# The third row tile of each expert in a capacity-limited expert stage works on 308 rows in place of 384

## The chip, the cores and the metric

The kernel is one program on one core of a Trainium2 chip. The metric is the device time of the whole program in microseconds (us), taken as the median of several runs. The profile is one further execution of the same program.

## The reference, cut to what matters

The program is a stack of two layers; the first layer's feed-forward part is a mixture of 8 experts with a capacity. Every token (T = 4096, width D = 256) goes to its K = 2 best experts; each expert takes at most C of them, in order, and drops the rest:

```python
C = int(round(K * T * CAP_RATIO / E))            # 1075 rows of one expert
buf = zeros((E, C + 1, D)).at[e_ord, pos].add(x_disp)[:, :C]
h = gelu(einsum('ecd,edh->ech', buf, W1) + b1, approximate=False)   # D = 256 -> H = 1024
y = einsum('ech,ehd->ecd', h, W2) + b2                              # H = 1024 -> D = 256
out = einsum('tk,tkd->td', cw, y_tk)             # weighted sum of a token's two experts
```

The other stages are: a modulation table, a Mamba-like mixer, two routings, a correlation attention, and a second mixture of experts without a capacity.

## The kernel before

The stages run one after the other, with a barrier of all engines between them. The stage concerned is `experts_by_place`. Each expert has a fixed place of ROUNDS0 = 3 tiles with R = TS0 = 384 row slots each (SB = 3 blocks of P = 128), 1152 slots for the 1075 rows it may take. So the third tile of each expert holds at most 1075 - 768 = 307 rows in use; the remaining slots of its third block are filled by rows that are added to spare rows of the output buffer. There are 24 tiles in a fixed order; tile t has `t.place` 0, 1 or 2 within its expert, and t.par chooses between two buffers.

Per tile the engines do this:

- SyncE (`weights`, L1253) loads an expert's W1, b1, W2, b2 into one of two buffers.
- GpSimd gathers three blocks of rows with indirect DMAs (`rows`, L1283), the rows' weights (L1289), and adds the finished rows of the tile three before to memory (`add_rows`, L1298), three indirect DMAs each, 128 rows per DMA.
- TensorE: `up` (L1438) makes the hidden activations, 8 groups of 128 hidden units. A group is 6 matmuls: two halves of the contraction, each with three products, since every operand is split into a high and a low float32r part (`product`, L1425). The stationary operand is 128x128 of W1, the moving one the rows of the tile (384 columns), and the result goes to one of four PSUM tiles `hp`. Then `turn` (L1435) transposes the next tile's rows with 6 transposes, and `down` (L1451) makes the output of the tile before: for each of the 3 row blocks 24 matmuls (8 groups, 3 products), whose stationary operand is 128x128 of the hidden activations and whose moving one is W2 (256 columns). So a tile is 48 + 6 + 72 instructions.
- ScalarE (`body`, L1344): 8 Gelu (L1353) out of `hp`, 4 copies of the high part (L1358), 3 scalings of the gate rows (L1341), the high part of the next tile's transposed rows (`hi_x`, L1333), and once per expert the high parts of W1 and W2 (L1321, L1327).
- VectorE: the low parts of the hidden activations (L1404), of the next rows (`lo_x`, L1384) and of the weights (L1376, L1380), and the output of the tile before (`out`: bias L1391, weight L1395).

TensorE's order in the body of tile t is `up(t)`, `turn(t+1)`, `down(t-1)`. `up` of group m waits until the Gelu of group m - 4 has emptied its PSUM tile, `up(t)` waits for the low part of the rows, `down(t-1)` for the low part of the hidden activations of t-1 and for the bias step of t-2.

Of the kernel before, what the change touches and what calls it, by code (L numbers as in the profile page):

```python
# [16 lines left out]
F32 = mybir.dt.float32  # L17
F32R = mybir.dt.float32r
I32 = mybir.dt.int32
ALU = mybir.AluOpType  # L20
ACT = mybir.ActivationFunctionType
AX = mybir.AxisListType
P = 128
# [7 lines left out]
KD = D // P  # L31
# [5 lines left out]
CAP = int(round(K * T * 1.05 / E))  # L37
# [5 lines left out]
TS0 = BLOCKS0 * P  # L43
ROUNDS0 = (CAP + TS0 - 1) // TS0
# [1127 lines left out]
def experts_by_place(nc, io, keep):  # L1172


    with ExitStack() as ctx:
        r = Room(nc, ctx, "ex0", keep)
        ident = keep["ident"]
        SB, R, NT0 = BLOCKS0, TS0, TILES0
        HI, LO = 0, 1
        w1 = [r.sb(f"w1_{i}", [P, KD, H]) for i in range(2)]  # L1180
        w2 = [r.sb(f"w2_{i}", [P, MH, D]) for i in range(2)]
        w1s = [r.sb(f"w1s_{i}", [P, 2, KD, H], F32R) for i in range(2)]
        w2s = [r.sb(f"w2s_{i}", [P, 2, MH, D], F32R) for i in range(2)]
        b1 = [r.sb(f"b1_{i}", [P, MH]) for i in range(2)]
# [4 lines left out]
        xTs = [r.sb(f"xTs{i}", [P, 2, KD, R], F32R) for i in range(2)]  # L1189
        hid = r.sb("hid", [P, MH, R])  # L1190
        hids = [r.sb(f"hids{i}", [P, 2, MH, R], F32R) for i in range(2)]
        y = [r.sb(f"y{i}", [P, SB, D]) for i in range(2)]
        tp = r.ps("tp", [P, KD, 512])
# [12 lines left out]
        W1, W2, B1, B2 = (io[f"{n}_0"] for n in ("w1", "w2", "b1", "b2"))  # L1206
        h_rows = io["h0"].rearrange("t g d -> t (g d)")
        TURN = 2 * ROUNDS0

        def tile(i, m):  # L1210

# [103 lines left out]
        @block.scalar  # L1315
        def _(act):
            def hi_w1(t):
                if later(t, 2 * ROUNDS0):
                    act.wait_ge(h_mm.sem, h_mm.at(t.n - ROUNDS0 - 1))
                act.wait_ge(w1_in[t.wb].sem, loads(32, t))  # L1320
                nc.scalar.activation(w1s[t.wb][:, HI], w1[t.wb][:, :, :], ACT.Copy).then_inc(w1_hi.sem, 1)  # L1321

            def hi_w2(t):
                if later(t, 2 * ROUNDS0):
                    act.wait_ge(y_mm.sem, y_mm.at(t.n - ROUNDS0 - 1))
                act.wait_ge(w2_in[t.wb].sem, loads(32, t))
                nc.scalar.activation(w2s[t.wb][:, HI], w2[t.wb][:, :, :], ACT.Copy).then_inc(w2_hi.sem, 1)  # L1327

            def hi_x(t):
                if later(t, 2):  # L1330
                    act.wait_ge(h_mm.sem, h_mm.at(t.n - 2))
                act.wait_ge(turned.sem, turned.at(t.n))
                nc.scalar.activation(xTs[t.par][:, HI], tp[:, :, 0:R], ACT.Copy).then_inc(x_hi.sem, 1)  # L1333

            def gates(t):
                if later(t, 2):
                    act.wait_ge(y_ok.sem, y_ok.at(t.n - 2))
                act.wait_ge(x_in[t.par].sem, times(16 * SB, t))
                act.wait_ge(wsl_in[t.par].sem, times(16 * SB, t))
                for s in range(SB):  # L1340
                    ins = nc.scalar.activation(gw[t.par][:, s, :], xin[t.par][:, s, D:], ACT.Copy, scale=wsl[t.par][:, s:s + 1])  # L1341
                ins.then_inc(gw_ok.sem, 1)

            def body(t):  # L1344
                if not later(t):
                    hi_w1(t)
                    hi_x(t)
                    hi_w2(t)
                if later(t):
                    act.wait_ge(h_lo.sem, h_lo.at(t.n - 1))  # L1350
                for m in range(MH):
                    act.wait_ge(h_mm.sem, h_mm.at(t.n, m + 1))
                    nc.scalar.activation(hid[:, m, :], hp[m % 4][:, 0:R], ACT.Gelu, bias=b1[t.wb][:, m:m + 1]).then_inc(h_ok.sem, 1)  # L1353
                    if m % 2:
                        if m == 1 and later(t, 2):
                            act.wait_ge(y_mm.sem, y_mm.at(t.n - 2))
                        act.wait_ge(h_ok.sem, h_ok.at(t.n, m + 1))
                        nc.scalar.activation(hids[t.par][:, HI, m - 1:m + 1, :], hid[:, m - 1:m + 1, :], ACT.Copy).then_inc(h_hi.sem, 1)  # L1358
                    if m == 3:
                        gates(t)  # L1360
                if not final(t):
                    hi_x(after(t))
                if t.place == 1 and not last_expert(t):
                    hi_w1(after(t, ROUNDS0 - 1))
                if t.place == 2 and not last_expert(t):
                    hi_w2(after(t))

            tiles(act, body)

        @block.vector  # L1370
        def _(dve):
            V = nc.vector

            def lo_w1(t):
                dve.wait_ge(w1_hi.sem, w1_hi.at(t.e))
                V.tensor_tensor(w1s[t.wb][:, LO], w1[t.wb][:, :, :], w1s[t.wb][:, HI].bitcast(F32), ALU.subtract).then_inc(w1_lo.sem, 1)  # L1376

            def lo_w2(t):
                dve.wait_ge(w2_hi.sem, w2_hi.at(t.e))
                V.tensor_tensor(w2s[t.wb][:, LO], w2[t.wb][:, :, :], w2s[t.wb][:, HI].bitcast(F32), ALU.subtract).then_inc(w2_lo.sem, 1)  # L1380

            def lo_x(t):
                dve.wait_ge(x_hi.sem, x_hi.at(t.n))
                V.tensor_tensor(xTs[t.par][:, LO], tp[:, :, 0:R], xTs[t.par][:, HI].bitcast(F32), ALU.subtract).then_inc(x_lo.sem, 1)  # L1384

            def out(t):
                dve.wait_ge(w2_in[t.wb].sem, loads(32, t))
                dve.wait_ge(y_mm.sem, y_mm.at(t.n))
                if later(t, 2):
                    dve.wait_ge(y_out[t.par].sem, times(16 * SB, t) - 16 * SB)  # L1390
                V.tensor_tensor(y[t.par][:, :, :], yp[:, 0:SB, :], b2[t.wb][:, :].unsqueeze(1).to_broadcast([P, SB, D]),  # L1391
                                ALU.add).then_inc(y_b.sem, 1)
                dve.wait_ge(gw_ok.sem, gw_ok.at(t.n))
                dve.wait_ge(y_b.sem, y_b.at(t.n))
                V.tensor_tensor(y[t.par][:, :, :], y[t.par][:, :, :], gw[t.par][:, :, :], ALU.mult).then_inc(y_ok.sem, 1)  # L1395

            def body(t):
                if not later(t):
                    lo_w1(t)
                    lo_x(t)  # L1400
                    lo_w2(t)
                for m in range(1, MH, 2):
                    dve.wait_ge(h_hi.sem, h_hi.at(t.n, m // 2 + 1))
                    V.tensor_tensor(hids[t.par][:, LO, m - 1:m + 1, :], hid[:, m - 1:m + 1, :],  # L1404
                                    hids[t.par][:, HI, m - 1:m + 1, :].bitcast(F32), ALU.subtract).then_inc(h_lo.sem, 1)
                if not final(t):
                    lo_x(after(t))
                if t.place == 1 and not last_expert(t):
                    lo_w1(after(t, ROUNDS0 - 1))
                if t.place == 2 and not last_expert(t):  # L1410
                    lo_w2(after(t))
                if later(t):
                    out(after(t, -1))

            tiles(dve, body)
            out(tile(None, NT0 - 1))

        @block.tensor
        def _(pe):
            def product(out, terms):  # L1420

                n = 0
                for a, b in terms:
                    for i, j in ((HI, HI), (HI, LO), (LO, HI)):
                        mm = nc.tensor.matmul(out, a(i), b(j), start=(n == 0), stop=(n == 3 * len(terms) - 1))  # L1425
                        n += 1
                return mm
# [10 lines left out]
            def up(t):  # L1438
                if t.place == 0:
                    pe.wait_ge(w1_lo.sem, w1_lo.at(t.e))  # L1440
                pe.wait_ge(x_lo.sem, x_lo.at(t.n))
                for m in range(MH):
                    if m >= 4:
                        pe.wait_ge(h_ok.sem, h_ok.at(t.n, m - 3))
                    elif later(t):
                        pe.wait_ge(h_ok.sem, h_ok.at(t.n - 1, m + 5))
                    mm = product(hp[m % 4][:, 0:R], [(lambda s, k=k: w1s[t.wb][:, s, k, m * P:(m + 1) * P],
                                                      lambda s, k=k: xTs[t.par][:, s, k, :]) for k in range(KD)])
                    mm.then_inc(h_mm.sem, 1)

            def down(t):  # L1451
                if t.place == 0:
                    pe.wait_ge(w2_lo.sem, w2_lo.at(t.e))
                if later(t):
                    pe.wait_ge(y_b.sem, y_b.at(t.n - 1))
                pe.wait_ge(h_lo.sem, h_lo.at(t.n))
                for s in range(SB):
                    mm = product(yp[:, s, :], [(lambda i, m=m: hids[t.par][:, i, m, s * P:(s + 1) * P],
                                                lambda i, m=m: w2s[t.wb][:, i, m, :]) for m in range(MH)])
                mm.then_inc(y_mm.sem, 1)  # L1460

# [538 lines left out]
```

## Time and profile before

| what | value |
|---|---|
| median of 3 runs | 2974.09 us |
| the 3 runs | 2971.82 to 2974.28 us |
| the profiled execution, its own time | 2975.12 us |
| its span, from the first to the last instruction | 2973.3 us |
| TensorE's matmuls busy over the span | 85% |
| mean granted TensorE clock | 0.929 |

The span is 1.8 us less than the profiled execution's own time. Busy shares are means over all stages; the stage with the change lies between about 1281 and 1728 us of the span. A granted clock of 1.00 is 2.4 GHz, one of 0.50 is 1.2 GHz.

### The profile page before, as it was taken

The page shows a single profiled execution, that of the slowest core. Times are in us where ns is not written, and L with a number is a line of the kernel's source. Part 1 is how long each engine was busy: PE and PEld are TensorE (multiplying, and loading weights), DVE is VectorE, ACT ScalarE, POOL GpSimd, SP SyncE. Part 2 cuts the span into 40 slices and gives each one's busy share as a digit, 9 for nine tenths or more (in the row PEclk, how much of TensorE's full clock was granted, in tenths as well). Part 3 has the DMA queues.
Part 4 walks back from the last instruction along what each step waited for, and adds up shares of the span by engine and source line. Part 5 has one row for each costly group of instructions (what it writes and reads, how often), then busy time and mean ns, then how long its engine had stood idle before and what let it go on. Part 6 is the DMA issues. An engine that isn't in the chain of part 4 may idle for free. (4 is left out here: it accounts for less than half of the span.)

```text
span 2973.3 us, 33061 instructions
## 1 busy us (share of the span) xinstructions
PE 2536.4 (85%) x11182; PEld 1676.4 (56%) x11182; DVE 2150.7 (72%) x1840; ACT 1508.2 (51%) x2475; POOL 1335.5 (45%) x792
## 2 busy tenths in 40 slices
PE   5889898999989676579999947898989747999998
PEld 2334343434444232379999933454444336999997
DVE  1189999999999999534444417887979756777775
ACT  2565757666673633155665522322222014888886
POOL 0055666656665656356666410000000006778775
PEclk7999999999999988689999978998999866999999
DMA  4156565655556555354454240010101005888885
GB/s 138 44 143 169 144 169 129 163 149 149 155 136 152 132 155 142 66 153 101 108 116 100 43 117 0 15 43 14 43 0 43 0 29 168 249 257 256 255 250 152
DMA packets 233731, 360.04 MB, mean 121 GB/s; under 512 B 26194, under 2 KB 141650, under 8 KB 233634
## 3 DMA queue, kind: packets, MB, share of 16 engines
q1 hardware_dynamic: 195074, 299.73, 36.3%
q0 software_dynamic: 38400, 59.09, 9.2%
q8 instruction: 44, 0.72, 0.1%
q14 instruction: 53, 0.43, 0.1%
q10 hardware_dynamic: 160, 0.07, 0.0%
HBM read 320.16 MB, written 47.05 MB: 124 GB/s over the span
## 5 line engine op out<-in xcount | busy, mean ns | idle before, releaser
L576 POOL TENSOR_TENSOR mam_w<-mam_w,mam_bc 128x1024 f32<-128x1024 f32 x256 | 601.5, 2350 | 556.0 <-DVE mam_wp L509 556.0
L605 PE MATMUL mam_yacc<-mam_w,keep_ident 128*128 128x512 f32 x1024 | 515.3, 629 | 114.3 <-POOL mam_w L576 113.3
L515 DVE TENSOR_TENSOR_SCAN mam_w<-mam_dA,mam_wp 128x1024 f32<-128x1024 f32 x256 | 585.5, 2287 | 36.8 <-ACT mam_dA L386 6.7
L1882 PE MATMUL mix_bank<-mix_prod,keep_ident 128*128 128x512 f32 x864 | 404.5, 626 | 70.8 <-DVE mix_prod L1750 31.3
L605 PEld LDWEIGHTS mam_yacc<-mam_w,keep_ident 128*128 128x128 f32 x1024 | 190.7, 196 | 391.5 <-POOL mam_w L576 206.9
L386 ACT ACTIVATE mam_dA<-mam_delta,mam_a_neg 128x511 f32<-128x511 f32 x512 | 332.9, 711 | 127.3 <-DVE mam_w L515 126.9
L762 POOL TENSOR_SCALAR rt_tile_id<-keep_iota,rt_tile 128x72 fp32r<-128x72 f32 (+1 forms) x64 | 41.5, 663 | 753.3 <-DVE rt_tile L875 753.3
L509 DVE TENSOR_TENSOR mam_wp<-mam_du,mam_bc 128x1024 f32<-128x1024 f32 x256 | 344.6, 1346 | 31.6 <-DMA mam_bc<-s_bc 6.4
L1882 PEld LDWEIGHTS mix_bank<-mix_prod,keep_ident 128*128 128x128 f32 x864 | 171.5, 201 | 290.0 <-issue 216.9
L647 PE MATMUL mam_fb<-mam_xs,mam_w_conv 128*128 128x512 f32 x512 | 239.6, 594 | 3.5 <-ACT mam_raw L392 3.5
L1125 PE MATMUL ex_hp<-ex_xTs,ex_w1s 128*128 128x256 f32 x1872 | 232.4, 284 | 6.8 <-issue 4.9
L1125 PE MATMUL ex_yp<-ex_w2s,ex_hids 128*128 128x256 f32 x1872 | 231.7, 283 | 0.9 <-DVE ex_w2s L1082 0.9
L1125 PEld LDWEIGHTS ex_hp<-ex_xTs,ex_w1s 128*128 128x128 f32 x1872 | 228.0, 191 | 7.5 <-issue 5.1
L1125 PEld LDWEIGHTS ex_yp<-ex_w2s,ex_hids 128*128 128x128 f32 x1872 | 224.7, 188 | 1.1 <-DVE ex_w2s L1082 1.1
L1425 PE MATMUL ex_hp<-ex_xTs,ex_w1s 128*128 128x384 f32 x1152 | 210.8, 342 | 5.3 <-DVE ex_xTs L1384 5.3
L1425 PE MATMUL ex_yp<-ex_w2s,ex_hids 128*128 128x256 f32 x1728 | 210.9, 283 | 1.1 <-DVE ex_y L1391 1.1
L1425 PEld LDWEIGHTS ex_hp<-ex_xTs,ex_w1s 128*128 128x128 f32 x1152 | 205.6, 191 | 5.9 <-DVE ex_xTs L1384 3.6
L1425 PEld LDWEIGHTS ex_yp<-ex_w2s,ex_hids 128*128 128x128 f32 x1728 | 206.6, 188 | 1.3 <-DVE ex_y L1391 1.3
L1404 DVE TENSOR_TENSOR ex_hids<-ex_hid,ex_hids 128x768 fp32r<-128x768 f32 x96 | 92.0, 958 | 138.4 <-ACT ex_hids L1358 138.4
L1353 ACT ACTIVATE ex_hid<-ex_hp,ex_b 128x384 f32<-128x384 f32 x192 | 104.9, 571 | 159.9 <-PE ex_hp L1425 157.2
L1002 POOL DMA_INDIRECT out<-ex_y,keep_dest x78 | 157.4, 2018 | 62.0 <-DVE ex_y L1097 50.2
L647 PEld LDWEIGHTS mam_fb<-mam_xs,mam_w_conv 128*128 128x128 f32 x512 | 97.4, 191 | 129.2 <-issue 129.2
(251 smaller groups left out, 3817.5 us busy)
## 6 DMA issues: line engine op xcount, KB each, us to landing
mam_bc<-s_bc SPq DMA_DIRECT2D x256, 512.0 KB, 4.9
ex_w<-in_w SPq DMA_DIRECT2D x94, 1024.0 KB, 5.7
s_h<-s_modrow SPq DMA_DIRECT2D x16, 512.0 KB, 11.3
ex_b<-in_b SPq DMA_DIRECT2D x47, 128.0 KB, 3.8
mam_x<-in_x SPq DMA_DIRECT2D x8, 512.0 KB
mam_xres<-in_x SPq DMA_DIRECT2D x8, 512.0 KB, 7.6
mam_rep<-s_modrow SPq DMA_DIRECT2D x8, 512.0 KB, 8.4
s_x<-mam_x SPq DMA_DIRECT2D x8, 512.0 KB, 5.9
```

What stands on the lines that cost most here:

```text
L386: ins = nc.scalar.activation(dA[q % 4][:, m, 1:], delta[par][:, m0 + m, 1:], ACT.Exp, scale=a_neg[:, m0 + m, n:n + 1])
L509: nc.vector.tensor_tensor(wp[:, :, :], du[par][:, m0:m0 + 2, :], bn, ALU.mult).then_inc(bu_ok.sem, 1)
L515: nc.vector.tensor_tensor_scan(w[q % 4][:, :, :].rearrange("p m t -> p (m t)"), dA[q % 4][:, :, :].rearrange("p m t -> p (m t)"), wp[:, :, ...
L576: nc.gpsimd.tensor_tensor(w[q % 4][:, :, :], w[q % 4][:, :, :], cn, ALU.mult).then_inc(hc_ok.sem, 1)
L605: ins = nc.tensor.matmul(yacc[:, m, :], ident[:, :], w[q % 4][:, m, :], start=False, stop=(q % NS == NS - 1))
L647: ins = nc.tensor.matmul(bank[kind, i][0:rows, :], todo[n][0], todo[n][1], start=(n == 0), stop=(n == len(todo) - 1))
L1002: pool.indirect_dma_start(io["out"], bass.IndirectOffsetOnAxis(ap=keep["dest"][:, n * SB + s:n * SB + s + 1], axis=0), y[n % 2][:, s, :], ...
L1125: mm = nc.tensor.matmul(out, a(i), b(j), start=(n == 0), stop=(n == 3 * len(terms) - 1))
L1353: nc.scalar.activation(hid[:, m, :], hp[m % 4][:, 0:R], ACT.Gelu, bias=b1[t.wb][:, m:m + 1]).then_inc(h_ok.sem, 1)
L1404: V.tensor_tensor(hids[t.par][:, LO, m - 1:m + 1, :], hid[:, m - 1:m + 1, :], hids[t.par][:, HI, m - 1:m + 1, :].bitcast(F32), ALU.subtrac ...
L1425: mm = nc.tensor.matmul(out, a(i), b(j), start=(n == 0), stop=(n == 3 * len(terms) - 1))
L1882: mm = nc.tensor.matmul(bank[:, b0 + i, :], ident[:, :], prod[n % 4][:, 512 * i:512 * (i + 1)], start=a, stop=z)
```

## The change

A constant REST = 1075 - 768 = 307, made even, 308, is the number of rows on which a tile in place 2 works; places 0 and 1 keep 384. Everything on the hidden side that went over the 384 columns goes over `filled(t)` columns: both halves of the split rows, the `up` matmuls, the Gelu, and both halves of the split hidden activations. `down` still has three blocks, but the third block of a tile in place 2 has 52 rows: its 24 matmuls have a stationary operand of 52 columns in place of 128 and write 52 PSUM partitions. The moving operand there stays W2 with 256 columns. The gathers, the transposes, the bias and weight steps of `out` and the additions to memory still go over 384 rows. No instruction is added or removed.

```diff
+        REST = CAP - (ROUNDS0 - 1) * TS0
+        REST += REST % 2
+
+        def filled(t):
+
+            return REST if t.place == ROUNDS0 - 1 else R
+
+        def blocks(t):
+            return [(s, min(P, filled(t) - s * P)) for s in range(SB)]
...
-                nc.scalar.activation(xTs[t.par][:, HI], tp[:, :, 0:R], ACT.Copy).then_inc(x_hi.sem, 1)
+                nc.scalar.activation(xTs[t.par][:, HI, :, 0:filled(t)], tp[:, :, 0:filled(t)], ACT.Copy).then_inc(x_hi.sem, 1)
...
-                    nc.scalar.activation(hid[:, m, :], hp[m % 4][:, 0:R], ACT.Gelu, bias=b1[t.wb][:, m:m + 1]).then_inc(h_ok.sem, 1)
+                    nc.scalar.activation(hid[:, m, 0:filled(t)], hp[m % 4][:, 0:filled(t)], ACT.Gelu, bias=b1[t.wb][:, m:m + 1]).then_inc(h_ok.sem, 1)
...
-                    V.tensor_tensor(hids[t.par][:, LO, m - 1:m + 1, :], hid[:, m - 1:m + 1, :],
-                                    hids[t.par][:, HI, m - 1:m + 1, :].bitcast(F32), ALU.subtract).then_inc(h_lo.sem, 1)
+                    V.tensor_tensor(hids[t.par][:, LO, m - 1:m + 1, 0:filled(t)], hid[:, m - 1:m + 1, 0:filled(t)],
+                                    hids[t.par][:, HI, m - 1:m + 1, 0:filled(t)].bitcast(F32), ALU.subtract).then_inc(h_lo.sem, 1)
...
-                    mm = product(hp[m % 4][:, 0:R], [(lambda s, k=k: w1s[t.wb][:, s, k, m * P:(m + 1) * P],
-                                                      lambda s, k=k: xTs[t.par][:, s, k, :]) for k in range(KD)])
+                    mm = product(hp[m % 4][:, 0:filled(t)], [(lambda s, k=k: w1s[t.wb][:, s, k, m * P:(m + 1) * P],
+                                                      lambda s, k=k: xTs[t.par][:, s, k, 0:filled(t)]) for k in range(KD)])
...
-                for s in range(SB):
-                    mm = product(yp[:, s, :], [(lambda i, m=m: hids[t.par][:, i, m, s * P:(s + 1) * P],
+                for s, n in blocks(t):
+                    mm = product(yp[0:n, s, :], [(lambda i, m=m: hids[t.par][:, i, m, s * P:s * P + n],
                                                 lambda i, m=m: w2s[t.wb][:, i, m, :]) for m in range(MH)])
```

The copy of the high part of the hidden activations and the low part of the rows are cut to `0:filled(t)` in the same way.

## Rows read from the trace of the kernel before

**Rows 1.** The page: span, TensorE's matmul busy time, and the granted clock by slice.

```profile
span 2973.3 us, 33061 instructions
PE 2536.4 (85%) x11182; PEld 1676.4 (56%) x11182; DVE 2150.7 (72%) x1840; ACT 1508.2 (51%) x2475; POOL 1335.5 (45%) x792
PEclk7999999999999988689999978998999866999999
```

**Rows 2.** Stretches: start:end, length, busy (x instructions) by engine, clock, DMA share, GB/s.

```profile
1281.00:1310.30 29.30, 23.97 (x114) 23.29 (x115) 9.96 (x10) 20.36 (x32) 14.83 (x13) 0.79 0.47 156
1310.30:1700.00 389.70, 389.70 (x2786) 388.94 (x2785) 178.55 (x169) 232.76 (x369) 258.77 (x191) 1.00 0.45 97
```

**Rows 3.** Timeline of TensorE: start, length, instruction, count, [idle before, releaser].

```profile
1318.93 8.62 PE L1425 MATMUL ex_hp<-ex_xTs,ex_w1s 128*128 128x384 f32 x48
1327.38 0.82 PE L1435 MATMUL ex_tp<-keep_ident,ex_xin 128*128 128x128 f32 x6
1327.96 8.78 PE L1425 MATMUL ex_yp<-ex_w2s,ex_hids 128*128 128x256 f32 x72
1336.57 8.61 PE L1425 MATMUL ex_hp<-ex_xTs,ex_w1s 128*128 128x384 f32 x48
...
1689.57 8.61 PE L1425 MATMUL ex_hp<-ex_xTs,ex_w1s 128*128 128x384 f32 x48
1698.02 8.71 PE L1425 MATMUL ex_yp<-ex_w2s,ex_hids 128*128 128x256 f32 x72
1707.83 8.80 PE L1425 MATMUL ex_yp<-ex_w2s,ex_hids 128*128 128x256 f32 x72 [1.11 <-DVE ex_y L1391]
```

**Rows 4.** Waits from 1310 to 1700 us: in total, times, longest.

```profile
ACT ex_hid L1353 <- PE ex_hp L1425: 150.1, 44, 7.6
...
POOL s_x L1298 <- DVE ex_y L1395: 77.5, 22, 11.9
```

**Rows 5.** Groups of the stage by form: busy us, mean ns, idle before.

```profile
L1425 PE MATMUL ex_yp<-ex_w2s,ex_hids 128*128 128x256 f32 x1728 | 210.9, 283 | 1.1 <-DVE ex_y L1391 1.1
L1425 PE MATMUL ex_hp<-ex_xTs,ex_w1s 128*128 128x384 f32 x1152 | 210.8, 342 | 5.3 <-DVE ex_xTs L1384 5.3
```

**Rows 6.** Timeline of TensorE in the last stage, the same product with 256 columns.

```profile
2514.74 5.85 PE L1125 MATMUL ex_hp<-ex_xTs,ex_w1s 128*128 128x256 f32 x48
2520.43 0.60 PE L1135 MATMUL ex_tp<-keep_ident,ex_xin 128*128 128x128 f32 x4
```

**Rows 7.** Timeline of TensorE where stationary operands have 8 and 96 columns.

```profile
19.58 1.95 PE L163 MATMUL set_colp<-set_sT,set_wmod 128*128 128x8 f32 x16
21.49 5.32 PE L156 MATMUL set_rowp<-set_wmod,set_sT 128*8 128x512 f32 x12
26.74 1.95 PE L163 MATMUL set_colp<-set_sT,set_wmod 128*128 128x8 f32 x16
...
327.82 1.88 PE L647 MATMUL mam_fb<-mam_su,mam_w_x 128*96 128x512 f32 x4
329.53 1.88 PE L605 MATMUL mam_yacc<-mam_w,keep_ident 128*128 128x512 f32 x4
```

**Rows 8.** What touches the hidden tile, by shape: ns min/median/max, first and last start.

```profile
L1055 ACT ACTIVATE ex_hid<-ex_hp,ex_b x312: 449/462/477, 2491.3 to 2949.1; 128x256 f32<-128x256 f32 x156
L1353 ACT ACTIVATE ex_hid<-ex_hp,ex_b x192: 558/571/587, 1286.8 to 1698.8; 128x384 f32<-128x384 f32 x192
```

**Rows 9.** Timeline of all engines: the split of the next tile's rows.

```profile
1329.54 0.80 ACT L1333 ACTIVATE ex_xTs<-ex_tp 128x768 fp32r<-128x768 f32 x1
...
1330.55 0.95 DVE L1384 TENSOR_TENSOR ex_xTs<-ex_tp,ex_xTs 128x768 fp32r<-128x768 f32 x1
```

**Rows 10.** Timeline of TensorE at slower paces: a routing, and the mixer.

```profile
1252.83 1.88 PE L778 MATMUL rt_source_p<-rt_tile_id,rt_lane_hot 128*128 128x72 f32 x6
...
1766.93 1.03 PE L1860 MATMUL mix_bank<-mix_w_qkv,mix_hT 128*128 128x256 f32 x4
1767.80 1.88 PE L1860 MATMUL mix_bank<-mix_w_qkv,mix_hTc 128*128 128x512 f32 x4
```

**Rows 11.** The stretch of that routing, columns as in rows 2.

```profile
1245.00:1266.00 21.00, 19.85 (x64) 16.07 (x64) 20.39 (x100) 0.00 (x0) 19.67 (x32) 0.50 0.83 110
```

More of the change, by code:

```diff
@@ L1357, in body @@
                         act.wait_ge(h_ok.sem, h_ok.at(t.n, m + 1))
-                        nc.scalar.activation(hids[t.par][:, HI, m - 1:m + 1, :], hid[:, m - 1:m + 1, :], ACT.Copy).then_inc(h_hi.sem, 1)
+                        nc.scalar.activation(hids[t.par][:, HI, m - 1:m + 1, 0:filled(t)], hid[:, m - 1:m + 1, 0:filled(t)], ACT.Copy).then_inc(h_hi.sem, 1)
                     if m == 3:
@@ L1383, in lo_x @@
                 dve.wait_ge(x_hi.sem, x_hi.at(t.n))
-                V.tensor_tensor(xTs[t.par][:, LO], tp[:, :, 0:R], xTs[t.par][:, HI].bitcast(F32), ALU.subtract).then_inc(x_lo.sem, 1)
+                V.tensor_tensor(xTs[t.par][:, LO, :, 0:filled(t)], tp[:, :, 0:filled(t)], xTs[t.par][:, HI, :, 0:filled(t)].bitcast(F32), ALU.subtract).then_inc(x_lo.sem, 1)
             def out(t):
```

## The prediction

> **What bounds the kernel now.** I read the page first: TensorE is busy 85% of a span of 2973.3 us, but that is a mean over seven stages [rows 1], so it says nothing of this one. The second view is the stretches of the expert stage. Its first 29 us fill the pipeline (TensorE busy 23.97 of 29.30 us); from 1310.3 to 1700 us TensorE's matmuls are busy 389.70 of 389.70 us, at a granted clock of 1.00, which is 2.4 GHz, while VectorE has 178.55, ScalarE 232.76 and GpSimd 258.77 us [rows 2]. The reader is to see an engine without a gap, and no other above two thirds. The third view, TensorE's timeline, gives the period: an up phase starts at 1318.93 and the next at 1336.57, 17.64 us apart, of which 8.45 us are up, 0.58 the transposes and 8.61 down [rows 3]. The fourth, the waits, says in which direction the engines lean: between 1310 and 1700 us ScalarE waits 150.1 us for the up matmuls and GpSimd 77.5 us for finished rows, and no wait of TensorE reaches the list [rows 4]. A matmul there that gets shorter therefore makes the stage shorter one for one, and the stage's end is followed by a barrier, so the program too.
>
> **Up, 48 matmuls per third tile.** There are 8 third tiles (the first is the one that starts at 1318.93, the last at 1689.57, both in the stretch of full clock [rows 3]), so 8 x 48 = 384 matmuls go from 384 to 308 moving columns. Today one takes 8.45 / 48 = 176.0 ns from start to start. The trace has the same product with 256 columns in the last stage: 2520.43 - 2514.74 = 5.69 us for 48, 118.5 ns each [rows 6]. 308 lies between the two, so I need no extrapolation: (176.0 - 118.5) / 128 = 0.449 ns per column, 76 columns are 34.1 ns, and 384 of them 13.1 us. The other bound takes one column per cycle at 2.4 GHz, 0.417 ns, and leaves the 16 ns that a matmul of 384 has above its 160 ns of columns untouched: 76 x 0.417 = 31.7 ns, in all 12.2 us. The two paces differ because the 256-column matmul has only 11.8 ns above its columns, and nothing tells me at which width the rest appears. I take the middle, 12.6 us, and keep 12.2 and 13.1 for the range.
>
> The Trainium skill (TensorE: Matmul & The Clock Gate, Back-to-back issue gap) gives N/2.4 + 2.5 ns per matmul at the full clock. Its slope would make the saving 12.2 us, the lower bound above; its constant does not agree with this case, where 16 and 11.8 ns stand above the columns, so the rows decide.
>
> **Down, the third block.** 8 x 24 = 192 matmuls keep their 256 moving columns and change only the stationary operand, from 128 to 52 columns. A matmul in down takes 8.61 / 72 = 119.6 ns [rows 3], that is 12.9 ns above the 106.7 ns of its 256 columns. I cost this at no gain. The 12.9 ns are not evidently the load, because an up matmul of 384 columns, with 53 ns more to hide the same load behind, has no less overhead. If all of it went with the smaller load, 192 x 12.9 ns = 2.5 us would be gained; this end is kept for the range.
>
> There is also a possible loss. Where TensorE goes between stationary operands of 8 and of 128 columns, the trace shows a step. The 12 matmuls with 8 columns take 26.74 - 21.49 = 5.25 us up to the next form. One of them takes 0.430 us: (5.32 - 1.88) / 8, the length of twelve less that of four matmuls of the same 512 columns. Twelve are 5.16 us, and 0.09 to 0.10 us remain for the change of form. From 96 columns to 128 there is no step: 329.53 - 327.82 = 1.71 us for four, 0.428 each [rows 7]. 52 lies exactly as far from 8 as from 96, so the rows leave the choice open; I take the dearer one, 0.1 us at each change. A third tile's 52-column block is entered and left once, so 16 changes cost 1.6 us. The bounds are nothing, and a complete wait for the matmul in flight, (283 - 120) ns [rows 5] x 16 = 2.6 us.
>
> The Trainium skill (TensorEngine Tiling (Array Packing), Key Properties and When to Use Tiling) counts a stationary free dimension of up to 64 as column tiling, and says that changing the tiling mode drains the engine. By that rule 52 behaves like 8 and the 1.6 us are due; were it not so, the sum below would be 1.6 us lower. The step behind 8 columns and its absence behind 96 agree with it.
>
> **ScalarE and VectorE.** A Gelu has a median of 571 ns at 384 columns and of 462 at 256 [rows 8], so about 506 at 308: 8 x 65 = 0.5 us less per third tile, and the four high copies, twice as wide, save about as much again. These savings cost and bring nothing, because TensorE covers them. What has to hold is that ScalarE is not late when TensorE's up phase shrinks by 1.6 us. Up and ScalarE's eight Gelus shrink together. The work that would be late first is the split of the next tile's rows: its high part starts at 1329.54 and its low part ends at 1330.55 + 0.95 = 1331.50 [rows 9], while the up phase that needs it starts at 1336.57 [rows 3]. That is 5.1 us of cover, and the 8.6 us of down in front of it do not shrink. GpSimd's DMAs are not changed; it has 77.5 us of waiting over 22 tiles [rows 4], 3.5 us per tile, against an average of 0.5 us per tile that the period loses. What lies behind the last up phase (two down phases and the last addition to memory) stays as it is: the 1.11 us wait for the bias step at 1707.83 [rows 3] moves forward whole, with both of its ends.
>
> **Sum.** -12.6 (up) + 0 (down) + 1.6 (changes of form) = -11.0 us. Against the profiled execution's own time, 2975.12, that is 2964.1 and a span of 2962.3. The median of the runs shown, 2974.09, lies 1.0 us below the profiled one, so I predict 2963.1 us.
>
> **The rivals.**
>
> *308 columns fall out of the fast pace (slower).* The float32r products of the routing, with only 72 moving columns, take up to 1.88 / 6 = 0.31 us [rows 10], at a granted clock of 0.50 [rows 11]; the 72 columns alone are 60 ns at 1.2 GHz. So something makes narrow ones slow; partly it is VectorE, which feeds them one by one. 256 and 384 columns are both fast [rows 3, 6], which speaks against a slow 308. The price: a plain float32 matmul of 256 columns takes (1767.80 - 1766.93) / 4 = 0.218 us [rows 10], 0.85 ns per column, so 308 take 262 ns, 86 more than now; 384 x 86 ns = +33.0, with +1.6 that is 2974.1 + 34.6 = 3008.7 us. It decides as soon as one of the 308-column matmuls takes more than 176.0 - 4.2 = 171.8 ns.
>
> *The 52-column block is slow (slower).* If a stationary operand of 52 columns threw the split products to the same float32 pace, each of the 192 would take 218 in place of 120 ns, +18.8 us: -11.0 + 18.8 = +7.8, 2981.9 us. For it speaks only that no float32r product with a narrow stationary operand is in the trace; against it, that the 8-column float32 ones keep 0.430 us for 512 columns like all others [rows 7].
>
> *The change gives nothing.* Another engine would have to take over the period. GpSimd is the nearest: its work without waiting is 17.6 - 3.5 = 14.1 us per tile, and the shortened tile is 16.2, so the bound is not reached, unless its DMAs take 2 us longer. Then the time would stay at 2974.
>
> *The full gain.* 13.1 in up, 2.5 in down, no step: -15.6, 2958.5 us.
>
> **How the numbers follow.** Forecast, 2960 to 2966 us: 0.75. More, 2957 to 2960: 0.12. Half of it or nothing, 2966 to 2974: 0.06. Slow block: 0.03. Slow 308: 0.03; 0.01 for anything else slower. The forecast's own bounds are -13.1 - 2.5 = -15.6 and -12.2 + 2.6 = -9.6, so 2958.5 to 2964.5; the runs shown spread over 2.5 us, so I widen by that at the upper end, and half a microsecond below: 2958 to 2967. A measurement of this kernel can tell about 0.2%, 5.9 us, from no change. The forecast is 0.37%, and the first two cases and the near part of the third give faster 0.89, same 0.04, slower 0.07.
>
> **What would show it.** In the timeline after, up phases of third tiles of 6.8 to 6.95 us from start to start (in place of 8.45), those of other tiles unchanged; the down phases of third tiles 8.6 to 8.8 us, 0.2 us above the others if the step exists; the third block's weight loads shorter; TensorE without gaps from 1310 on, so that the stage ends 11 us earlier. A gap of TensorE in front of an up phase would show ScalarE late; the 308-column matmul at over 172 ns, or the third block at over 4 us in place of 2.9, would prove me wrong. The other stages should keep their lengths; if one moves by microseconds, for instance by another course of the granted clock, the total is off with every step right.

## The result, and the profile after

The changed kernel has a median of 2955.7 us (5 runs, 2953.6 to 2961.0) against 2973.7 for the kernel before (2971.8 to 2974.3); the ratio is 0.9945, 95% interval [0.9932, 0.9959]. The sign is as forecast, the size is not: 18 us less where 11.0 were forecast, and below the range's lower end of 2958. In two later comparisons the same pair gave 0.9955 [0.9942, 0.9968] and 0.9950 [0.9937, 0.9964]. Over all runs of this study the 15 of the changed kernel have a mean of 2955.2 and the 68 of the kernel before one of 2969.9 us: 14.7 us less, give or take 1.4 (twice the standard error).

The page of the changed kernel, as in [rows 1]:

```profile
span 2954.1 us, 33061 instructions
PE 2519.0 (85%) x11182; PEld 1660.2 (56%) x11182; DVE 2144.2 (73%) x1840; ACT 1498.3 (51%) x2475; POOL 1333.7 (45%) x792
PEclk8999999999999998679999968999999867999999
```

The stretch of the stage behind its filling, as in [rows 2]: TensorE is still without a gap, at full clock.

```profile
1306.30:1680.00 373.70, 373.70 (x2763) 373.15 (x2761) 171.52 (x168) 220.49 (x363) 254.23 (x190) 1.00 0.46 100
```

TensorE's timeline, to be laid beside [rows 3]:

```profile
1314.91 7.04 PE L1434 MATMUL ex_hp<-ex_xTs,ex_w1s 128*128 128x308 f32 x48
1321.79 0.82 PE L1444 MATMUL ex_tp<-keep_ident,ex_xin 128*128 128x128 f32 x6
1322.36 8.79 PE L1434 MATMUL ex_yp<-ex_w2s,ex_hids 128*128 128x256 f32 x72
1330.99 8.62 PE L1434 MATMUL ex_hp<-ex_xTs,ex_w1s 128*128 128x384 f32 x48
1339.44 0.82 PE L1444 MATMUL ex_tp<-keep_ident,ex_xin 128*128 128x128 f32 x6
1340.02 8.71 PE L1434 MATMUL ex_yp<-ex_w2s,ex_hids 128*128 128x256 f32 x72
1348.57 8.61 PE L1434 MATMUL ex_hp<-ex_xTs,ex_w1s 128*128 128x384 f32 x48
...
1674.06 7.04 PE L1434 MATMUL ex_hp<-ex_xTs,ex_w1s 128*128 128x308 f32 x48
...
1690.74 8.73 PE L1434 MATMUL ex_yp<-ex_w2s,ex_hids 128*128 128x256 f32 x72 [1.11 <-DVE ex_y L1400]
```

The up phase of a third tile takes 1321.79 - 1314.91 = 6.88 us from start to start in place of 8.45, 143.3 ns per matmul. The down phase that holds the 52-column block is the one at 1340.02 (a tile's down follows the up phase of the next tile): 8.55 us in place of 8.61. The row still reads "128*128 ... x72", because a row of this view merges the forms of one line. The lines by form show the block itself, and the Gelu that had been worked out at 506 ns:

```profile
L1434 PE MATMUL ex_hp<-ex_xTs,ex_w1s 128*128 128x308 f32 x384 | 56.3, 306 | 0.0
...
L1362 ACT ACTIVATE ex_hid<-ex_hp,ex_b 128x308 f32<-128x308 f32 x64 | 30.8, 507 | 49.5 <-PE ex_hp L1434 49.5
...
L1434 PE MATMUL ex_yp<-ex_w2s,ex_hids 128*52 128x256 f32 x192 | 23.5, 278 | 0.0
```

From the first up phase of a third tile to the last down phase the kernel before takes 1707.83 - 1318.93 = 388.90 us [rows 3], the changed one 1690.74 - 1314.91 = 375.83: 13.07 us less. That is 8 x 1.57 = 12.6 of up and 7 x 0.06 to 0.07 = 0.5 of down. The spans differ by 19.2 us. So 6 us of the difference between these two traces lie where no instruction was changed: 4.0 us before the first third tile and 2.1 behind the last down phase. One place where this comes about is the start of the Mamba-like mixer, over 1200 us ahead of the change. First a stretch of the kernel before, with its granted clock (0.86), then the twelve matmuls in it:

```profile
50.00:90.00 40.00, 36.57 (x78) 15.69 (x78) 0.00 (x0) 12.98 (x30) 0.00 (x0) 0.86 0.07 20
```

```profile
56.93 7.49 PE L647 MATMUL mam_fb<-mam_hT,mam_w_in 128*128 128x512 f32 x12 [0.78 <-ACT mam_xs L392]
```

The same two in the changed kernel, where the clock of the stretch is 0.92:

```profile
50.00:90.00 40.00, 36.57 (x82) 15.55 (x81) 0.16 (x1) 14.09 (x33) 0.00 (x0) 0.92 0.06 18
```

```profile
56.45 5.39 PE L647 MATMUL mam_fb<-mam_hT,mam_w_in 128*128 128x512 f32 x12 [0.78 <-ACT mam_xs L392]
```

The reader is to see the same twelve matmuls in 7.49 and in 5.39 us: in one execution part of them ran at the lower level of the clock (granted 0.72 over 56.9 to 64.5 us, where the changed kernel's trace has 1.00). Whether this belongs to the change or to the single execution, one pair of traces can't say; the first experiments are about that.

### The profile page after: what moved, and what is told of

Its sections match the earlier page's. It is cut to its first block and busy times, and to the rows that moved or that the text cites. A ratio compares the mean times of both kernels' runs of the same rounds, so it can differ in the third digit from the quotient of the medians.

```text
span 2954.1 us, 33061 instructions
## 1 busy us (share of the span) xinstructions
PE 2519.0 (85%) x11182; PEld 1660.2 (56%) x11182; DVE 2144.2 (73%) x1840; ACT 1498.3 (51%) x2475; POOL 1333.7 (45%) x792
## 5 line engine op out<-in xcount | busy, mean ns | idle before, releaser
L1125 PEld LDWEIGHTS ex_hp<-ex_xTs,ex_w1s 128*128 128x128 f32 x1872 | 228.4, 191 | 8.1 <-issue 5.1
L1125 PE MATMUL ex_yp<-ex_w2s,ex_hids 128*128 128x256 f32 x1872 | 231.8, 283 | 0.9 <-DVE ex_w2s L1082 0.9
L1125 PEld LDWEIGHTS ex_yp<-ex_w2s,ex_hids 128*128 128x128 f32 x1872 | 224.7, 188 | 1.1 <-DVE ex_w2s L1082 1.1
L1434 PE MATMUL ex_yp<-ex_w2s,ex_hids 128*128 128x256 f32 (+1 forms) x1728 | 210.3, 282 | 1.1 <-DVE ex_y L1400 1.1
L1434 PEld LDWEIGHTS ex_yp<-ex_w2s,ex_hids 128*128 128x128 f32 (+1 forms) x1728 | 205.6, 181 | 1.3 <-DVE ex_y L1400 1.3
L1434 PE MATMUL ex_hp<-ex_xTs,ex_w1s 128*128 128x384 f32 (+1 forms) x1152 | 197.2, 330 | 5.3 <-DVE ex_xTs L1393 5.3
L1434 PEld LDWEIGHTS ex_hp<-ex_xTs,ex_w1s 128*128 128x128 f32 x1152 | 192.5, 190 | 5.9 <-DVE ex_xTs L1393 3.6
L1413 DVE TENSOR_TENSOR ex_hids<-ex_hid,ex_hids 128x768 fp32r<-128x768 f32 (+1 forms) x96 | 86.9, 905 | 129.2 <-ACT ex_hids L1367 129.2
L1362 ACT ACTIVATE ex_hid<-ex_hp,ex_b 128x384 f32<-128x384 f32 (+1 forms) x192 | 100.6, 550 | 155.3 <-PE ex_hp L1434 153.5
```

Source lines behind the costliest of these rows:

```text
L1362: nc.scalar.activation(hid[:, m, 0:filled(t)], hp[m % 4][:, 0:filled(t)], ACT.Gelu, bias=b1[t.wb][:, m:m + 1]).then_inc(h_ok.sem, 1)
L1413: V.tensor_tensor(hids[t.par][:, LO, m - 1:m + 1, 0:filled(t)], hid[:, m - 1:m + 1, 0:filled(t)], hids[t.par][:, HI, m - 1:m + 1, 0:filled ...
```

## The experiments

### Both kernels again, and each half of the change alone

Theory A: the change is worth some 13 us and acts only in its stage; what the first comparison showed above that is a granted clock that takes another course in each execution. Rival B: all 18 us belong to the change. Rival C: the narrow block in down does more than its 0.5 us. Four kernels: each of the two unchanged, the moving side alone, and the stationary side alone. All four are timed on one chip.

The kernel before, unchanged:

> The kernel before, unchanged, as a measure of what varies by itself. Theory A (the change acts only in the stage, some 13 us; the remaining 5 us of the difference between the two traces is a granted clock that takes another course in each execution): ratio 1.000, but in its trace single stretches outside the stage, such as the first 130 us, differ from the first trace of the same kernel by 1 to 3 us. Rival B (all 18 us belong to the change): the trace of this one agrees with the first trace of the kernel before within 0.5 us at every landmark.

The changed kernel, unchanged:

> The changed kernel, unchanged. Theory A: between the first up phase of a third tile and the last down phase of the stage 13.1 us less than before, in each trace; the whole 13 to 18 us less, with runs that differ among themselves by some 5 us. Rival B: 18 us less, with the stage starting 2.9 us earlier again.

Only the moving side:

```diff
-            return [(s, min(P, filled(t) - s * P)) for s in range(SB)]
+            return [(s, P) for s in range(SB)]
```

> Only the moving side is cut: third tiles run up, Gelu and the splits on 308 rows, while down still uses three full 128-column blocks (its last 76 stationary columns are then old values, so the rows beyond 308 of a third tile are not computed from this tile). Theory A: up phases of third tiles 6.88 us, down 8.61: 12.6 us less from the first third tile to the last down. Rival C (the 52-column block is worth more than the 0.5 us read from the trace, because it shortens something else as well): 2 us or more short of the full change in that stretch.

Only the stationary side:

```diff
-            return REST if t.place == ROUNDS0 - 1 else R
+            return R
...
-            return [(s, min(P, filled(t) - s * P)) for s in range(SB)]
+            return [(s, REST - s * P if t.place == ROUNDS0 - 1 and s == SB - 1 else P) for s in range(SB)]
```

> Only the stationary side is cut: the third block of a third tile has 52 columns in down, everything else works on 384 rows. Theory A: 0.06 us less per third tile, 0.5 us in all, not measurable in the whole time (ratio 1.000). My prediction's step at each change of form would have made it 1.6 us slower. Rival C: 2 us or more faster in the stretch from the first third tile to the last down.

Later, on another chip, both kernels once more:

> The changed kernel once more, for the size of the whole: 13.1 us in the stretch from the first third tile to the last down, as in two traces before; whole difference 13 to 15 us, ratio 0.9950 to 0.9956. Should the ratio come out at 0.9945 or lower again, something outside the stage belongs to the change.

> The kernel before once more: ratio 1.000, stretch of the stage 388.9 us, and a course of the granted clock before the stage that puts its start anywhere within 3 us of the other traces, 1274.5 to 1281 us.

Measured, with the landmarks read from each trace's timeline of TensorE (start of the first up phase of a third tile, start of the last down phase, and the span):

| kernel | ratio, interval | first third tile | last down | between | span |
|---|---|---|---|---|---|
| before, first trace | - | 1318.93 | 1707.83 | 388.90 | 2973.3 |
| before again | 1.0003 [0.9995, 1.0012] | 1316.13 | 1705.03 | 388.90 | 2969.2 |
| before, third time | 0.9997 [0.9988, 1.0006] | 1313.02 | 1702.03 | 389.01 | 2961.6 |
| only the stationary side | 1.0001 [0.9992, 1.0010] | 1316.04 | 1704.53 | 388.49 | 2969.8 |
| only the moving side | 0.9959 [0.9947, 0.9972] | 1314.66 | 1691.00 | 376.34 | 2951.1 |
| changed, first trace | 0.9945 [0.9932, 0.9959] | 1314.91 | 1690.74 | 375.83 | 2954.1 |
| changed again | 0.9955 [0.9942, 0.9968] | 1315.03 | 1690.86 | 375.83 | 2951.8 |
| changed, third time | 0.9950 [0.9937, 0.9964] | 1311.22 | 1687.05 | 375.83 | 2948.0 |

The column "between" hardly moves within one kernel, and it carries the change: -12.56 for the moving side, -0.41 for the stationary side, -13.07 for both, so the parts add to within 0.1. The other columns move by themselves. Three traces of the kernel before have spans from 2961.6 to 2973.3 us, 11.7 us apart. These are the two landmarks of the third one:

```profile
1313.02 8.61 PE L1425 MATMUL ex_hp<-ex_xTs,ex_w1s 128*128 128x384 f32 x48
...
1702.03 8.80 PE L1425 MATMUL ex_yp<-ex_w2s,ex_hids 128*128 128x256 f32 x72 [1.11 <-DVE ex_y L1391]
```

The unchanged kernel's own third trace reaches its first third tile at 1313.02, 1.9 us earlier than the first trace of the changed kernel (1314.91). Rival B in its strict form is out: neither the early start nor a landmark agreement within 0.5 us holds. The stage starts at 1280.96 us in the first trace of the kernel before and at 1274.85 in the third, which is inside the expected 1274.5 to 1281, near both ends.

Theory A named the granted clock as the only cause of such differences, and that is more than the traces show. The stage's first instruction on TensorE waits for the gathered rows, and in two traces of one kernel this wait differs by 2.9 us:

```profile
1280.96 1.54 PE L1435 MATMUL ex_tp<-keep_ident,ex_xin 128*128 128x128 f32 x6 [15.72 <-DMA ex_xin<-s_h,keep_source]
```

```profile
1274.85 1.54 PE L1435 MATMUL ex_tp<-keep_ident,ex_xin 128*128 128x128 f32 x6 [12.83 <-DMA ex_xin<-s_h,keep_source]
```

So 2.9 of the 6.1 us between these two starts lie in a wait that ends with a DMA. TensorE is idle in it, so its clock has no part in them. What the other 3.2 us are made of stays open. Behind the stage the clock does show: in the attention (`mix` in the rows, the mixer in the prediction) the same 1568 matmuls keep TensorE busy for 562.9 us in the second trace of the kernel before and for 557.9 in the third, VectorE is busy 516 us in both, and the stage takes 4.7 us less.

Rival C is out by the kernel with only the stationary side. Its down phase, start to start, is 1351.27 - 1342.70 = 8.57 us:

```profile
1342.70 8.73 PE L1434 MATMUL ex_yp<-ex_w2s,ex_hids 128*128 128x256 f32 x72
1351.27 1.04 PE L1434 MATMUL ex_hp<-ex_xTs,ex_w1s 128*128 128x384 f32 x5
```

### Other numbers of stationary columns

The prediction charged 0.1 us at each change between 128 and few stationary columns, as the first stage shows it [rows 7], and none of it came. Is it due only below some width, or was it never one of the form? Two kernels give the third block of down other column counts by place (rows beyond them are not computed):

```diff
-            return [(s, min(P, filled(t) - s * P)) for s in range(SB)]
+            return [(s, (96, 32, 52)[t.place] if s == SB - 1 and (t.i is not None or t.m > 1) else P) for s in range(SB)]
```

> The changed kernel, but the third block of down has 96 stationary columns in place 0, 32 in place 1, 52 in place 2 (from the third tile on; the rows left out are not computed). Theory D (a step at each change to and from a narrow stationary operand exists, but only at 32 columns or fewer, as behind the 8-column ones of the first stage): down phases of place 1 take 8.6 + 0.2 us, places 0 and 2 8.55 to 8.61. Theory E (the step was never one of the stationary form; a narrow block is a little cheaper, the narrower the more): all places at or below 8.61 us, place 1 the lowest, about 8.5; the pace in the block goes from 119.6 ns at 128 columns over 116 at 52 down to 114 at 32.

The second one has (64, 16, 8) in the same place:

> The same with 64, 16 and 8 stationary columns in places 0, 1, 2. Theory D: places 1 and 2 take 0.2 us more than place 0. Theory E: none above 8.61 us, 64 at about 8.56.

Two down phases and what follows each, in the kernel with 96, 32 and 52 columns. The first has the 32-column block, 8.50 us from start to start, the second the 96-column one, 8.64:

```profile
1371.43 8.66 PE L1434 MATMUL ex_yp<-ex_w2s,ex_hids 128*128 128x256 f32 x72
1379.93 8.61 PE L1434 MATMUL ex_hp<-ex_xTs,ex_w1s 128*128 128x384 f32 x48
...
1406.54 8.80 PE L1434 MATMUL ex_yp<-ex_w2s,ex_hids 128*128 128x256 f32 x72
1415.18 7.04 PE L1434 MATMUL ex_hp<-ex_xTs,ex_w1s 128*128 128x308 f32 x48
```

And in the kernel with 64, 16 and 8: the 8-column block 8.51 us, the 64-column one 8.58:

```profile
1392.59 8.68 PE L1434 MATMUL ex_yp<-ex_w2s,ex_hids 128*128 128x256 f32 x72
1401.10 8.61 PE L1434 MATMUL ex_hp<-ex_xTs,ex_w1s 128*128 128x384 f32 x48
...
1410.12 8.74 PE L1434 MATMUL ex_yp<-ex_w2s,ex_hids 128*128 128x256 f32 x72
1418.70 6.47 PE L1434 MATMUL ex_hp<-ex_xTs,ex_w1s 128*128 128x308 f32 x44
```

Theory D is out: with 8 columns, exactly the number that had the step in the first stage, there is none. Theory E holds in the main, with a small miss at 96 columns (8.64, where at most 8.61 was expected; the down phases without a cut take 8.63 in the same trace). What differs from the first stage is visible in the weight load. At the border of the 8-column block, in all engines' timeline, the load of the 8 columns starts at 1398.25, while the matmuls ahead of it are still running:

```profile
1398.13 0.40 PE L1434 MATMUL ex_yp<-ex_w2s,ex_hids 128*128 128x256 f32 x2
1398.25 0.09 PEld L1434 LDWEIGHTS ex_yp<-ex_w2s,ex_hids 128*8 128x8 f32 x1
```

### The same block in plain float32

The matmuls of the first stage are plain float32, those of the stage float32r. So the next kernel reads the third block's operands as float32, with 128, 32 and 52 stationary columns in places 0, 1, 2 (rows beyond them are not computed):

```diff
-            return [(s, min(P, filled(t) - s * P)) for s in range(SB)]
+            return [(s, (128, 32, 52)[t.place] if s == SB - 1 and (t.i is not None or t.m > 1) else P) for s in range(SB)]
...
+                    if s == SB - 1:
+                        mm = product(yp[0:n, s, :], [(lambda i, m=m: hids[t.par][:, i, m, s * P:s * P + n].bitcast(F32),
+                                                    lambda i, m=m: w2s[t.wb][:, i, m, :].bitcast(F32)) for m in range(MH)])
```

> The third block of down reads the same bytes as plain float32 instead of float32r, with 128, 32 and 52 stationary columns in places 0, 1, 2 (from the third tile on; rows left out are not computed, and all three split products are still made). Theory F (the step of 0.1 us at a change between 128 and few stationary columns exists only for plain float32: there the weight load isn't started ahead of the previous matmul's end): in places 1 and 2 the first matmul of the block starts some 0.1 us later than in place 0, and so does what follows the block. Theory G (the step of the first stage had another cause than the form): places 0, 1, 2 show the same spacing at the block's borders.

In TensorE's timeline the first down phase below has the block with 128 columns, the second the one with 32. The count is 96 and not 72, since each of the block's 24 plain float32 matmuls shows as two instructions:

```profile
1382.54 16.37 PE L1434 MATMUL ex_yp<-ex_w2s,ex_hids 128*128 128x256 f32 x96
1398.57 7.22 PE L1434 MATMUL ex_hp<-ex_xTs,ex_w1s 128*128 128x308 f32 x48
1405.63 0.82 PE L1444 MATMUL ex_tp<-keep_ident,ex_xin 128*128 128x128 f32 x6
1406.20 16.42 PE L1434 MATMUL ex_yp<-ex_w2s,ex_hids 128*128 128x256 f32 x96
1422.55 8.72 PE L1434 MATMUL ex_hp<-ex_xTs,ex_w1s 128*128 128x384 f32 x48
1431.11 0.82 PE L1444 MATMUL ex_tp<-keep_ident,ex_xin 128*128 128x128 f32 x6
```

From the start of down to the next transposes the wide one takes 1405.63 - 1382.54 = 23.09, less the 6.88 of a 308-column up phase 16.21 us; the narrow one 1431.11 - 1406.20 = 24.91, less 8.45, 16.46 us. (The up phase is taken off as a whole because its own first matmuls are shifted by the border.) Fewer stationary columns cost 0.25 us per block here, where in float32r they gain 0.1. All engines' timeline at the end of a 52-column block shows how:

```profile
1373.13 0.38 PE L1434 MATMUL ex_yp<-ex_w2s,ex_hids 128*52 128x256 f32 x1
1373.44 0.19 PEld L1434 LDWEIGHTS ex_hp<-ex_xTs,ex_w1s 128*128 128x128 f32 x1 [0.40 <-issue]
1373.44 0.44 PE L1434 MATMUL ex_hp<-ex_xTs,ex_w1s 128*128 128x384 f32 x1
```

The load of the next 128 columns isn't started ahead: it begins together with its own matmul, 0.31 us after the last one's start, where matmuls of this block otherwise follow each other in 0.216 us. That is the step of [rows 7], and theory F explains it: it comes with plain float32, whichever stage it is in. The block with 128 columns is plain float32 as well, between the same float32r blocks, and has no such step, so the change of type alone doesn't make it. Two borders of 0.09 make 0.19 of the 0.25 us; the rest isn't explained.

The last kernel tests the same with fewer rows. It is a real variant of the change: the transposes of a third tile's third block, plain float32 too, are cut to 52 rows.

```diff
-                for s in range(SB):
+                for s, n in blocks(t):
                     for k in range(KD):
-                        mm = nc.tensor.transpose(tp[:, k, s * P:(s + 1) * P], xin[t.par][:, s, k * P:(k + 1) * P], ident[:, :])
+                        mm = nc.tensor.transpose(tp[:, k, s * P:s * P + n], xin[t.par][0:n, s, k * P:(k + 1) * P], ident[0:n, 0:n])
```

> The changed kernel, and the transposes of a third tile's third block (plain float32) work on 52 rows instead of 128. Theory F, with rows as with columns: a step of 0.1 us on entering and on leaving, so that six transposes take 0.1 to 0.2 us longer than 0.57 us although less is moved, 0.8 to 1.6 us in all: not measurable in the whole time, ratio to the kernel before about 0.9955. Theory G: 0.57 us or less.

An uncut transpose phase, and then a cut one, each with the row behind it:

```profile
1388.91 0.82 PE L1444 MATMUL ex_tp<-keep_ident,ex_xin 128*128 128x128 f32 x6
1389.48 8.73 PE L1434 MATMUL ex_yp<-ex_w2s,ex_hids 128*128 128x256 f32 x72
...
1406.50 0.85 PE L1444 MATMUL ex_tp<-keep_ident,ex_xin 128*128 128x128 f32 x6
1407.28 8.81 PE L1434 MATMUL ex_yp<-ex_w2s,ex_hids 128*128 128x256 f32 x72
```

0.78 in place of 0.57 us, just above the 0.67 to 0.77 that were expected. The stretch from the first third tile to the last down grew from 375.83 to 1690.42 - 1312.85 = 377.57 us, by 1.7; seven cut phases lie in it, and 7 x 0.21 = 1.5. The ratio to the kernel before is 0.9964 [0.9952, 0.9977], against 0.9950 [0.9937, 0.9964] for the changed kernel on the same chip; that pair alone would not tell 1.7 us from nothing, the timeline does. Moving less data made the phase longer. None of the variants that still compute every row in use is faster than the changed kernel.

### Other numbers of moving columns

How does the price of an up matmul go with its width, and is there an edge below which it falls out of the fast pace (the prediction's first rival)? The moving side works on other widths by place; down keeps three full blocks (rows left out are not computed):

```diff
-            return REST if t.place == ROUNDS0 - 1 else R
+            return R if t.i is None and t.m < 2 else (320, 256, 254)[t.place]
...
-            return [(s, min(P, filled(t) - s * P)) for s in range(SB)]
+            return [(s, P) for s in range(SB)]
```

> The moving side of up (and the Gelu and splits) works on 320, 256 and 254 rows in places 0, 1, 2, down is over three full blocks (rows left out are not computed; from the third tile on). My revised reading is 0.449 ns per column between 256 and 384: 320 at 147.3 ns, 256 at 118.5 ns. Rival (a width below 256 falls out of the fast pace, which is what the narrow products of the routing showed): 254 columns at 216 ns or more, up phases above 10 us; if there is no such edge there, 254 takes 118 ns.

> The same with 192, 128 and 64 rows. If narrow products leave the fast pace: 192 at 160 to 330 ns, 128 at 109 to 220. If they don't, and the load of the next stationary operand sets the floor: about 112 ns for 192, 128 and 64 alike, the start-to-start time of the 8-column products.

In the first of the two, the up phases with 320 and 254 columns, each with the row behind it:

```profile
1375.17 7.20 PE L1434 MATMUL ex_hp<-ex_xTs,ex_w1s 128*128 128x320 f32 x48
1382.21 0.82 PE L1444 MATMUL ex_tp<-keep_ident,ex_xin 128*128 128x128 f32 x6
...
1406.32 5.84 PE L1434 MATMUL ex_hp<-ex_xTs,ex_w1s 128*128 128x254 f32 x48
1411.99 0.82 PE L1444 MATMUL ex_tp<-keep_ident,ex_xin 128*128 128x128 f32 x6
```

In the second, the one with 192:

```profile
1377.61 5.50 PE L1434 MATMUL ex_hp<-ex_xTs,ex_w1s 128*128 128x192 f32 x48
1382.95 0.82 PE L1444 MATMUL ex_tp<-keep_ident,ex_xin 128*128 128x128 f32 x6
```

Start to start over 48: 146.7 ns at 320 columns, 118.1 at 254, 111.3 at 192; the timelines also give 118.5 at 256 and 110.4 at 128. There is no edge: 254 costs what 256 does, and below some 250 columns a floor of 111 ns is reached, about what the 8-column products of the trace show. With 64 columns the first such phase ran at full clock:

```profile
1316.17 5.44 PE L1434 MATMUL ex_hp<-ex_xTs,ex_w1s 128*128 128x64 f32 x48
1321.44 0.87 PE L1444 MATMUL ex_tp<-keep_ident,ex_xin 128*128 128x128 f32 x6
```

That is 5.27 us, 109.8 ns per matmul, so the floor holds down to 64 columns. The seven later phases with 64 columns took 5.4 to 7.1 us, at granted clocks from 0.98 down to 0.73, though TensorE had no gap in them; the phases with 128 and 192 columns all stayed at 1.00. So the slow products of the routing are not slow for their 72 columns at full clock. They ran at a granted clock of 0.50 while VectorE, which feeds them, was busy 20.39 of 21.00 us [rows 11]; how much of their time is due to which of the two, no run here separates.

## Why the prediction was right or wrong

**The bound: right.** TensorE stayed busy 373.70 of 373.70 us, and no other engine took over. ScalarE's and GpSimd's waits stayed large:

```profile
ACT ex_hid L1362 <- PE ex_hp L1434: 147.4, 44, 7.5
...
POOL s_x L1307 <- DVE ex_y L1404: 68.5, 22, 11.9
```

**Up, -12.6 us: right, to the tenth.** 8 x 1.57 in each trace, and -12.56 in the kernel with nothing but that. Taking the middle between "one cycle per column" (12.2) and the interpolation from 256 columns (13.1) was luck in the last digit, but both bounds held. The price per column isn't uniform: 143.3 ns at 308 lies 1.4 above the straight line between 118.5 and 176.0.

**Down, 0 us: mis-sized by 0.5.** The narrow block gains 0.06 to 0.08 us per third tile, 0.5 us in all, a fifth of the 2.5 us kept as its bound. With 32 columns the gain is 0.11 us per block, 4.6 ns per matmul, so a part of the 12.9 ns above its moving columns goes with the stationary ones.

**Changes of form, +1.6 us: wrong.** This is the step of the sum that failed. The prediction found a true 0.1 us between 128 and 8 stationary columns, saw that 52 lies as far from 8 as from 96, and took the dearer row. The column count was the wrong thing to compare. The rows of 8 columns are plain float32, the change is float32r, and in float32r 64, 52, 32, 16 and 8 columns all come without a step, while in plain float32 52 and 32 pay it in this very stage. The rule of the Trainium skill that stood beside it (TensorEngine Tiling (Array Packing), Key Properties) says that a change of the tiling mode drains the engine; for float32r products of few stationary columns no trace here agrees, for plain float32 the 0.1 us agree with it, though the traces show only that the weight load comes late, not why. With this term at nothing and down at -0.5 the sum would have been -13.1 us, which is what the stretch between the landmarks lost.

**The base and the range: wrong, and by more than the sum.** The first measured median, 2955.7, lies 7.4 us below the 2963.1 that were forecast. The two terms above are 2.1 of them. With both terms right the forecast would have been 2974.1 - 13.1 = 2961.0, and 5.3 us would still be missing. The step that failed here is the one from the stage to the whole time: it took the median of three runs as the base, gave their spread of 2.5 us to the upper end of the range and half a microsecond to the lower, and put the other stages at no change. The 68 runs of the kernel before go from 2962.7 to 2974.3 us, over four times as far, and the three shown lay at the slow end: the mean of the 68 is 4.2 us below the base that was taken. What moved was outside the stage: the wait for the gathered rows by 2.9 us and the attention by 4.7 us between traces of one kernel. The prediction named this as a danger in its last sentence, but its range left no room for it.

**What stays open.** Over all runs the difference is 14.7 us, give or take 1.4, and the stage accounts for 13.1. The 1.6 us between them are only just beyond that uncertainty. Whether a shorter stage also shifts the clock's course behind it in its favour, or the runs were uneven by chance, the traces don't settle. From the attention's first matmul to the second VectorE instruction of the second routing (at about 2431.9 us in the first trace) the kernel before took 683.0, 683.2 and 678.5 us, the changed one 681.5, 678.9 and 678.7. The kernel with the cut transposes, whose stage is 11.4 us shorter than before, took 683.3 there, and in the whole its 6 runs gained 10.1 us by their mean against the 27 runs of the kernel before on its chip. Nothing beyond the stage shows in that one. The ratio of the last comparison, 0.9950, lies at the edge of the 0.9950 to 0.9956 that the stage alone was expected to give.

**The rivals.** The slow 308 and the slow block are out: 143.3 ns, and 278 ns in length per matmul against 283. Their prices were read wrong as well. The 0.218 us that the prediction took for a plain float32 matmul of 256 columns is one of the two instructions as which such a matmul shows: the four of that row are two matmuls in the program, and the float32 block above shows 48 instructions of 0.216 us for its 24. At 0.43 us per matmul the slow block would have cost 192 x (0.43 - 0.12) = 60 us and not 18.8, and the slow 308 would have been dearer in the same way. "Nothing gained" is out. "The full gain" had the right direction: 2.1 of the 4.6 us that it put on top of the forecast arrived.

## What to carry to other kernels

Where one engine runs without a gap, price a cut by start-to-start times from rows on both sides of the new size; here this hit 12.6 us to the tenth. A row that is to carry a fixed cost over to another place must agree in data type and kind of instruction, not only in the number in question. And before a range is put around a few tenths of a per cent, look at how much of the span runs at a changing clock or waits for a DMA: the stretch between two landmarks repeated within 0.1 us while the span of the same kernel moved by 12.

## What the runs showed of the hardware that was not expected

- In float32r a block with 64, 52, 32, 16 or 8 stationary columns between blocks of 128 is entered and left without a step. In plain float32 the weight load at a border between 128 and 52, 32 or 8 columns is not started ahead, and each border costs about 0.1 us (0.25 us per block of 32 in all). With 96 columns there is no step in plain float32 either [rows 7].
- Cutting two plain float32 transposes from 128 to 52 rows made a phase of six longer, 0.78 in place of 0.57 us.
- A float32r matmul with a new 128x128 stationary operand each time reaches a floor of 110 to 111 ns start to start from 192 columns down to 64; 254 columns are as fast as 256.
- A plain float32 matmul of 256 columns shows as two instructions of 0.216 us each, 0.43 us in all; in float32r the same matmul takes 0.12.
- In phases of 48 matmuls with 64 moving columns the granted clock fell to as low as 0.73 although TensorE had no gap; in the phases with 128 and 192 columns of the same trace it stayed at 1.00.
- One and the same kernel had spans from 2961.6 to 2973.3 us in three traces, with the stretch between the stage's landmarks at 388.90, 388.90 and 389.01 us.
